# A two-batch decoder layer per core: batch 1's normalisation moved to GpSimd, its chain one block earlier, fills of q, G and y in other blocks, and the quantisation of batch 0 on VectorE

## The edit

The widths of the blocks become 200, four of 234 and two of 232 in each batch row, with as many queries as before. Batch 1's second normalisation goes from VectorE to GpSimd, and T2, q, part of g and y go to other blocks or slots. The copy of G is issued behind the row sums and their reciprocals. The third normalisation of batch 0 stays on GpSimd but moves into the loop, its quantisation goes to VectorE behind the transpose, in the form that batch 1 already had, and T3, F and a head group move from the tail into the last block. ScalarE makes the feed forward's weights. The head groups of `yh` are cut otherwise, and the first two blocks' maxima and scores are issued in another order. The diff, its core:

```diff
@@ -37,15 +37,15 @@
     NT = NCH * P
     GROUP = 4 * S
     NG = Q // GROUP
-    WIDTHS = [[200, 200, 240, 240, 240, 240, 240], [240, 240, 240, 240, 240, 200, 200]]
-    NB, WIDEST, SLOT = len(WIDTHS[0]), 240, 256
+    WIDTHS = [[200, 234, 234, 234, 234, 232, 232], [232, 232, 234, 234, 234, 234, 200]]
+    NB, WIDEST, SLOT = len(WIDTHS[0]), 234, 256
     BLOCKS = [(b, sum(WIDTHS[b][:k]), WIDTHS[b][k]) for b in range(B) for k in range(NB)]
     LASTB = B * NB - 1
     TRIOS, EACH, PAIRS = 3, 4, NCH // 2
     FULL_RING, RING, LOW_RING = 4, 6, 4
     LEAD, APART, PIECES, PW = 3, 2, 3, 482
     PIECE_AT = [0, PW, NK - PW]
-    YHEADS = [(0, 3), (3, 6), (6, 9), (9, 12), (12, 14), (14, 16)]
+    YHEADS = [(0, 3), (3, 6), (6, 9), (9, 11), (11, 14), (14, 16)]
     T_PARTS = [slice(0, 8 * P), slice(8 * P, NT)]
     KB = 4 * DC // P
     PARTS = 4
...
...
@@ -232,19 +229,20 @@
         def put(g, slot, what, n, j, area):
             FILLS[g][slot].append((what, n, j, area))
 
-        for g, what in ((1, "S"), (2, "PT"), (3, "AO"), (5, "T2")):
+        for g, what in ((1, "S"), (2, "PT"), (3, "AO"), (4, "T2")):
             put(g, FIRST, what, 1, 0, WHOLE)
         put(1, SECOND, "q", 0, 2, OUT)
         put(2, SECOND, "q", 0, 3, WHOLE)
-        for g, j in ((4, 0), (8, 2)):
-            put(g, FIRST, "g", 0, j, OUT)
-            put(g, FIRST, "g", 0, j + 1, WHOLE)
-        for g, j in ((6, 0), (7, 1), (9, 2), (10, 3)):
+        for g, j in ((4, 0), (7, 2)):
+            put(g, SECOND, "g", 0, j, OUT)
+            put(g, SECOND, "g", 0, j + 1, WHOLE)
+        for g, j in ((5, 0), (6, 1), (8, 2), (9, 3)):
             put(g, FIRST, "q", 1, j, WHOLE)
-        put(10, SECOND, "y", 0, 0, OUT)
+        put(11, SECOND, "y", 0, 0, OUT)
         for j, g in enumerate((11, 12, 13)):
             put(g, FIRST, "yh", 1, j, WHOLE)
-        put(13, LATER, "yh", 1, 3, WHOLE)
+        for what, n, j in (("T3", 0, 0), ("F", 0, 0), ("yh", 1, 3)):
+            put(13, LATER, what, n, j, WHOLE)
 
 
         USES, AREA = [], []
...
@@ -266,7 +264,7 @@
                 use_of("pv", g - 1, 0, OUT)
             if APART <= g + 1 <= LASTB:
                 use_of("mt", g + 1, 0, WHOLE)
-        TAIL = [("T3", 0, 0, OUT), ("F", 0, 0, OUT), ("yh", 1, 4, WHOLE), ("yh", 1, 5, WHOLE), ("T3", 1, 0, OUT), ("F", 1, 0, WHOLE)]
+        TAIL = [("yh", 1, 4, OUT), ("yh", 1, 5, WHOLE), ("T3", 1, 0, OUT), ("F", 1, 0, WHOLE)]
         for item in TAIL:
             use_of(*item)
         USE = {item: use for use, item in enumerate(USES)}
@@ -401,10 +399,6 @@
             load_T(1)
             load_N(1)
 
-            freed(sp, USE["g", 0, 3])
-            for i, row, rows, k, to in STACKED:
-                sp.dma_start(G_st[to:to + rows, k, :, :], G[row:row + rows, 4 * i:4 * i + 4, 0:D]).then_inc(gst_in_s, 16)
-
             sp.wait_ge(o_evac, NB)
             sp.dma_start(sums[:, :], o_sb[0][DC:DC + 1, :].rearrange("p (h s) -> p h s", h=SP)).then_inc(sums_in_s, 16)
             for i, row, rows, k, to in STACKED:
@@ -414,9 +408,12 @@
             sp.wait_ge(recip_done, 1)
             sp.dma_start(rrow.rearrange("(h s) -> h s", h=SP), rsums[:, :]).then_inc(rrow_in_s, 16)
             sp.wait_ge(rrow_in_s, 16)
+            freed(sp, USE["g", 0, 3])
             for i, row, rows, k, to in STACKED:
                 sp.dma_start(r_st[to:to + rows, k, :],
                              rrow[i * GROUP:(i + 1) * GROUP].rearrange("(a q) -> a q", a=1).to_broadcast([rows, GROUP])).then_inc(rst_in_s, 16)
+            for i, row, rows, k, to in STACKED:
+                sp.dma_start(G_st[to:to + rows, k, :, :], G[row:row + rows, 4 * i:4 * i + 4, 0:D]).then_inc(gst_in_s, 16)
             for n in range(B):
 
                 freed(sp, USE["F", n, 0])
@@ -501,25 +498,15 @@
                 nc.gpsimd.tensor_tensor(out=pr_lo[:, i % LOW_RING, 0:each, 0:width], in0=full[:, i % FULL_RING, 0:each, 0:width],
                                         in1=pr_hi[:, i % RING, 0:each, 0:width].bitcast(F32), op=ALU.subtract).then_inc(pool_lo_done, 1)
 
-            def ffn_input(n):
-
-                if n == 0:
-                    power(2, 0)
-                else:
-                    pool.wait_ge(xn3_done, 1)
+            def normalize(i, n, dst, x, done):
+
+                power(i, n)
+                pool.wait_ge(rstd_done[i], n + 1)
+                nc.gpsimd.tensor_scalar(dst, x, mv[i][n][:, 0:1], rs[i][n][:, :], ALU.subtract, ALU.mult).then_inc(done, 1)
+
+            def ffn_residual(n):
+
                 nc.gpsimd.tensor_tensor(out=x2b[n][:, :], in0=x2[n][:, :], in1=fb_bc[:, :], op=ALU.add).then_inc(x2b_done, 1)
-
-            def quantize(n):
-
-                pool.wait_ge(rstd_done[2], n + 1)
-                chain.link(nc.gpsimd.tensor_scalar(xq[n][:, :], x2[n][:, :], mv[2][n][:, 0:1], rs[2][n][:, :], ALU.subtract, ALU.mult))
-                chain.link(nc.gpsimd.tensor_scalar(xneg[:, :], xq[n][:, :], scl[0:S, 3:4], 0.0, ALU.mult, ALU.min))
-                chain.link(nc.gpsimd.tensor_scalar(xq[n][:, :], xq[n][:, :], scl[0:S, 3:4], 0.0, ALU.mult, ALU.max))
-                chain.link(nc.gpsimd.tensor_scalar(xq[n][:, :], xq[n][:, :], QMAX, None, ALU.min))
-                chain.link(nc.gpsimd.tensor_tensor(out=xq[n][:, :], in0=xq[n][:, :], in1=xneg[:, :], op=ALU.add))
-                chain.link(nc.gpsimd.tensor_scalar(xq[n][:, :], xq[n][:, :], -QMAX, MAGIC, ALU.max, ALU.add))
-                nc.gpsimd.tensor_scalar(xq[n][:, :], xq[n][:, :], MAGIC, scl[0:S, 2:3], ALU.subtract,
-                                        ALU.mult).then_inc(xd_done, 1)
 
             def ones_head():
 
@@ -541,13 +528,17 @@
             split_N(0)
 
             for g in range(LASTB + 1):
+                if g == 3:
+                    normalize(1, 1, xn[1][:, :], x1[1][:, :], xn2_done)
+                elif g == 12:
+                    normalize(2, 0, xq[0][:, :], x2[0][:, :], xd_done)
+                    ffn_residual(0)
                 for p in range(TRIOS):
                     low(g, p)
                 if g == 1:
                     padding(1)
                     last_ones(1)
                 elif g == 3:
-                    power(1, 1)
                     split_T(1)
                 elif g == 5:
                     split_N(1)
@@ -555,16 +546,13 @@
                     pool.wait_ge(ffn_in_s, 16 * 4)
                     for n in range(B):
                         residual(n)
-                elif g == 8:
+                elif g == 9:
 
                     pool.wait_ge(ost_in_s, 16 * len(STACKED))
                     pool.wait_ge(rst_in_s, 16 * len(STACKED))
                     nc.gpsimd.tensor_tensor(out=o_st, in0=o_st, in1=r_st, op=ALU.mult).then_inc(on_done, 1)
-                elif g == 10:
-                    ffn_input(0)
-            pool.wait_ge(scl_done, 1)
-            quantize(0)
-            ffn_input(1)
+            pool.wait_ge(xn3_done, 1)
+            ffn_residual(1)
 
         @block.scalar
         def _(act):
@@ -681,6 +669,10 @@
             high_q(0, 1)
             high_N(0, 1)
 
+            def evacuated_first(g):
+
+                return g == LASTB or any(area == OUT for *_, area in FILLS[g][SECOND])
+
             for g in range(LASTB + 1):
                 take_row(g)
                 if g == 0:
@@ -689,7 +681,7 @@
                 elif g == 1:
                     for p in range(1, TRIOS):
                         high(0, p)
-                elif g == LASTB or OUT in [item[3] for item in FILLS[g][FIRST]]:
+                elif evacuated_first(g):
                     evacuate(g - 2)
                 for j in range(PAIRS):
                     exps(g, j)
@@ -697,18 +689,19 @@
                         for what, n, i, _ in FILLS[g][(FIRST, SECOND)[j // 2]]:
                             if what == "q":
                                 high_q(n, i)
-                    if j == 1 and any(item[0] == "y" for item in FILLS[g][SECOND]):
-                        evacuate(g - 2)
                     if g == LASTB and j % 2:
                         high(g, j // 2)
-                if 2 <= g < LASTB and not any(item[0] in ("g", "y") for slot in FILLS[g] for item in slot):
+                if g >= 2 and not evacuated_first(g):
                     evacuate(g - 2)
-                for what, n, i, _ in FILLS[g][FIRST]:
+                for what, n, i, _ in FILLS[g][SECOND]:
                     if what == "g":
                         take("g", i)
                 if g < LASTB:
                     for p in range(TRIOS if g > 0 else 1):
                         high(g, p)
+                if g == 8:
+                    act.wait_ge(ffn_in_s, 16 * 4)
+                    nc.scalar.activation(wffn_int[:, :], tern[:, :], ACT.Copy, bias=-1.0).then_inc(wffn_done, 1)
                 if g == 1:
                     self_exp(1)
                 if 1 <= g < 3:
@@ -738,7 +731,7 @@
                     nc.vector.bn_aggr(mv[i][n][:, :], st[i][n][:, :]).then_inc(stats_done[i], 1)
```

(117 more changed lines are left out.)

## What the kernel has to compute

```python
x = x + self_attention(layernorm(x), wq, wk, wv)        # S = 100, D = 128, causal, with rope
x = x + cross_attention(layernorm(x), ctx)               # ctx: 1444 x 96 for each batch row
x = x + ffn(layernorm(x), ternary_weight, bias, act_scale)

def cross_attention(x, ctx):                             # h = 16 heads of 64
    q = (x @ Wq).reshape(B, Nq, h, dh)
    k = (ctx @ Wk).reshape(B, Nk, h, dh)
    v = (ctx @ Wv).reshape(B, Nk, h, dh)
    attn = softmax(einsum('bqhd,bkhd->bhqk', q, k) * dh ** -0.5)
    return einsum('bhqk,bkhd->bqhd', attn, v).reshape(B, Nq, h * dh) @ Wo + bo

def ffn(x, w, bias, act_scale):
    scale = maximum(act_scale, 1e-5)
    x_int = clip(round(x / scale), -127, 127)
    return einsum('bsi,oi->bso', x_int * scale, w - 1.0) + bias
```

## Where the time went without the edit

| | before |
|---|---|
| median of 3 runs | 185.09 us (184.89 to 185.17) |
| profiled execution | 185.08 us, span of its slowest core 183.3 us |
| spans of the eight cores | 174.5 to 183.3 us |
| TensorE matmul busy | 165.0 us (90%) |
| TensorE weight load busy | 154.5 us (84%) |
| VectorE busy | 97.6 us (53%) |
| ScalarE busy | 105.3 us (57%) |
| GpSimd busy | 120.4 us (66%) |

### One profiled run, no edit

One profiled execution on the slowest core, in us unless ns is written; L12 is line 12 of the kernel. 1 busy time (PEld: TensorE's weight loads), 2 busy tenths in 40 slices (PEclk: granted clock), 3 DMA queues, 4 the chain that ended last, 5 costly groups with the idle time before them and its releaser, 6 DMA issues.

```text
span 183.3 us, 3568 instructions; the slowest of 8 cores (174.5 to 183.3 us)
## 1 busy us (share of the span) xinstructions
PE 165.0 (90%) x1355; PEld 154.5 (84%) x1355; DVE 97.6 (53%) x198; ACT 105.3 (57%) x198; POOL 120.4 (66%) x102
## 2 busy tenths in 40 slices
PE   7889999999999949997997999759979999999994
PEld 5668889898989849996996989659979999998883
DVE  2689726465743964414514697145116483837553
ACT  5427679596967827327527569436148394839510
POOL 2718959959599990596483773910994969599500
PEclk9999999999999995598599999995899999999999
DMA  5995440000000000000000002634000000000000
GB/s 106 240 249 191 129 126 6 0 2 0 4 2 4 0 0 0 4 0 0 0 0 4 0 0 57 161 96 134 0 5 0 0 4 0 0 0 4 0 15 11
DMA packets 5578, 7.10 MB, mean 39 GB/s; under 512 B 1218, under 2 KB 4506, under 8 KB 5562
## 3 DMA queue, kind: packets, MB, share of 16 engines
q1 hardware_dynamic: 5562, 6.88, 14.2%
HBM read 5.36 MB, written 0.11 MB: 30 GB/s over the span
## 4 chain that ended last, share of the span: by engine, by line
PE 71%; DVE 12%; DMA 7%; issue 3%; SPq 3%; ACT 3%; DVEq 0%; ACTq 0%
PE banks L1181 30%; PE banks L1268 23%; DMA wqk<-in_wqk 5%; DVE neg_cols L912 4%; PE banks L1229 3%; PE banks L1061 3%; DMA sums<-o_sb 2%; PE banks L1137 2%; DVE xn L754 2%; PE banks L1108 2%; SPq L406 2%; PE banks L1173 2%; PE banks L1240 2%; PE banks L1097 2%; PE banks L1039 1%
## 5 line engine op out<-in xcount | busy, mean ns | idle before, releaser
L501 POOL TENSOR_TENSOR pr_lo<-full,pr_hi 128x960 fp32r<-128x960 f32 (+3 forms) x39 | 77.6, 2002 | 31.2 <-ACT pr_hi L662 24.4
L654 ACT ACTIVATE full<-banks 128x480 f32<-128x480 f32 (+1 forms) x84 | 42.5, 555 | 20.5 <-PE banks L1181 19.7
L1181 PE MATMUL banks<-q_hi,cT_hi 96*128 96x240 f32 (+1 forms) x168 | 36.1, 299 | 6.0 <-DVE q_lo L785 5.9
L662 ACT ACTIVATE pr_hi<-full 128x960 fp32r<-128x960 f32 (+1 forms) x42 | 37.9, 974 | 0.1
L1181 PE MATMUL banks<-q_lo,cT_hi 96*128 96x240 f32 (+1 forms) x168 | 35.9, 298 | 0.0
L1181 PEld LDWEIGHTS banks<-q_hi,cT_hi 96*128 96x128 f32 x168 | 28.6, 212 | 6.6 <-issue 3.4
L1181 PE MATMUL banks<-q_hi,cT_lo 97*128 97x240 f32 (+1 forms) x168 | 30.7, 292 | 0.4 <-ACT q_hi L645 0.4
L1268 PE MATMUL banks<-pr_hi,cN_hi 128*97 128x240 f32 (+1 forms) x168 | 29.1, 287 | 0.0
L1181 PEld LDWEIGHTS banks<-q_lo,cT_hi 96*128 96x128 f32 x168 | 28.7, 214 | 0.0
L1268 PE MATMUL banks<-pr_hi,cN_lo 128*96 128x240 f32 (+1 forms) x154 | 27.1, 285 | 0.0
L1268 PE MATMUL banks<-pr_lo,cN_hi 128*97 128x240 f32 (+1 forms) x154 | 26.8, 281 | 0.0
(11 more groups left out here) (155 smaller groups left out, 186.2 us busy)
## 6 DMA issues: line engine op xcount, KB each, us to landing
cN_raw<-in_ctx SPq DMA_DIRECT2D x2, 528.0 KB
wqk<-in_wqk SPq DMA_DIRECT2D x2, 448.0 KB, 7.5
wvo<-in_wvo SPq DMA_DIRECT2D x2, 448.0 KB, 9.8
cT_raw<-in_ctxT SPq DMA_DIRECT2D x1, 576.0 KB, 4.7
cT_raw<-in_ctxT SPq DMA_DIRECT2D x1, 384.0 KB, 9.7
G_st<-G SPq DMA_DIRECT2D x2, 192.0 KB, 3.9
wqk<-o_sb SPq DMA_DIRECT2D x2, 150.0 KB, 2.4
wvo<-rrow SPq DMA_DIRECT2D x2, 150.0 KB, 2.7
```

The costliest lines, as they stand in the source:

```text
L501: nc.gpsimd.tensor_tensor(out=pr_lo[:, i % LOW_RING, 0:each, 0:width], in0=full[:, i % FULL_RING, 0:each, 0:width], in1=pr_hi[:, i % RING, ...
L654: nc.scalar.activation(full[:, i % FULL_RING, two_of, 0:width], scores_at[:, j, :, 0:width], ACT.Exp, scale=float(DH) ** -0.5).then_inc(ex ...
L662: nc.scalar.activation(pr_hi[:, i % RING, :, 0:width], full[:, i % FULL_RING, :, 0:width], ACT.Copy).then_inc(hi_done, 1)
L1181: mm = nc.tensor.matmul(scores_at[:, j, i, 0:width], keys[b][0:keys_rows, a * P:(a + 1) * P], queries[b][0:keys_rows, at:at + width], star ...
```

## Expected

TensorE was taken to set the pace, each of its waits lengthening the span. From 185.1 us, 9.9 of waits and 8 of clock came off: 167.2, trimmed to 166.5 us where no core keeps a dip; range 162 to 173.

## Timing with the edit

Change in run time: -11.9%.

The kernel took 161.91 us (161.83 to 163.62, 4 runs), and the kernel before, on the same chip, 184.99 us (183.44 to 185.17): 23.1 us less. Some executions of a kernel are slower than others, with a lower clock on some cores, so the ratio is taken from the fast ones alone: it is 0.881, with a 95% interval of 0.870 to 0.893 (the two medians give 0.875). On three other chips the kernel before took 179.57 to 186.74 us in 21 executions; even the quickest of them is 16 us above the slowest of the kernel after.

The account below looks back on a forecast made before the run.

Parts of the forecast that it names:

- The waits, forecast at 9.9 us: TensorE's waits on the slowest core: 5.9 us for q's low halves, 2.9 for column maxima, 1.1 before y; all removed.
- The stretch with batch 1's normalisation: TensorE's wait for batch 1's column maxima, behind VectorE's 4.15 us normalisation; moving that off VectorE was to save 2.9 us.
- The three in which q had been late: TensorE's waits in three places for q's low halves; filling q one block before it is needed was to save 5.9 us.
- VectorE held off by GpSimd: Batch 1's normalisation on VectorE took 4.15 us, elsewhere 0.35; with GpSimd busy all the while, VectorE was taken as held off.
- The clock, forecast at 8 of 11.9 us: Slowest core's clock 0.935, fastest 0.980; 11.9 us counted as lost, 8 taken back since one core may keep a dip.
- The reason that the step gave for the dips: The prediction said the clock dips begin behind TensorE's waits, so without waits most dips should go.
- the evacuation ahead of y: TensorE's 1.1 us wait on the slowest core for ScalarE's evacuation before y; evacuating earlier was to remove it.
- The quantisation on VectorE, 1 us saved and 1 us given back: Last block: T3, F, third head group avoid VectorE, 1 us saved; quantisation before VectorE's last low halves, 1 us given back.
- The widths: Blocks of 234 instead of 240 columns, the total unchanged: evens the blocks, worth nothing by itself.

## Looking back

### Why the prediction was right in its direction and too small

The kernel became 23.1 us faster (184.99 to 161.91 us), where 18.6 us were forecast. In what follows q stands for the queries with the key weights folded in, G for the output weights with the value weights folded in, y for the output of batch 0's cross attention, and a `row` for the small matmuls that put the maxima of a block in place.

**The main cause: waits of TensorE, and the clock that they cost.** With idle matmuls put where TensorE waited, y one block later and GpSimd's product for y behind the next block's low halves, the kernel before took 173.06 us instead of 185.12 us, at a granted clock of 1.000 on all eight cores, though batch 1's normalisation still took 4.08 us and q was as late as ever. So about 12 of the 23.1 us are clock. The other 11 us (173.06 - 161.91) are the waits themselves, gone as idle time. The share of the clock depends on the execution: against the quickest of seven executions of the kernel before on that chip, 181.78 us, the filled kernel gains 8.7 us. An estimate from the trace of before agrees with the split: span times granted clock is 171.0 to 172.3 us on each of its eight cores, whose spans lie between 174.5 and 183.3 us, and the filled kernel's spans at full clock are 170.4 to 171.3 us.

**The waits, forecast at 9.9 us.** Too small by 1.3 us: 11.2 us went. Of the two kernels that run at full clock, the kernel before with its waits filled and the kernel after, the stretches from one row of maxima to the next (TensorE's `row`) can be set side by side. The stretch with batch 1's normalisation, between these two rows in the filled kernel and these two in the kernel after, shrank from 12.95 to 9.76 us, 3.2 us (2.9 forecast):

```profile
54.63 0.28 PE L1246 MATMUL banks<-ident_r,neg_cols 128*1 128x128 f32 x2
67.58 0.28 PE L1246 MATMUL banks<-ident_r,neg_cols 128*1 128x128 f32 x2
```

```profile
53.68 0.28 PE L1226 MATMUL banks<-ident_r,neg_cols 128*1 128x128 f32 x2
63.44 0.28 PE L1226 MATMUL banks<-ident_r,neg_cols 128*1 128x128 f32 x2
```

The three in which q had been late shrank from 10.95, 10.97 and 11.19 us to 9.43, 9.58 and 9.45, together 4.7 us. I had put 5.9 us down for them, which was read on the slowest core, where part of the path ran at half clock; on the fastest core of the kernel before the same waits were 4.7 us. Put back alone into the kernel after, the late q cost 3.5 to 4.2 us on cores that stayed at full clock. What the sum missed is smaller: the fill of G in the second slot (10.20 to 9.45 us), the maxima's new order at the start (6.87 to 6.16 us), and the two stretches around y (9.55 to 8.67 and 12.86 to 12.04 us).

**VectorE held off by GpSimd.** Right. When GpSimd was made to stand still during VectorE's normalisation, the operation took 0.34 us instead of 4.15 us on the same engine (4.06 to 4.15 us on the eight cores of the kernel before). The stretch from row to row around it, read on a core with full clock there in each kernel, shrank from 12.93 to 10.18 us. In the trace of before the operation began at 61.98 us and ended at 66.13, and GpSimd's timeline of before shows what ran meanwhile:

```profile
61.60 4.43 POOL L501 TENSOR_TENSOR pr_lo<-full,pr_hi 128x960 fp32r<-128x960 f32 x2
66.21 0.69 POOL L499 TENSOR_TENSOR pr_hi<-full,pr_hi 36x240 fp32r<-36x240 f32 x1 [0.17 <-POOL pr_lo L501]
```

The Trainium skill, page "SBUF — State Buffer", section "Who interferes with whom", says that VectorE's `tensor_scalar` can enter a mode that takes a port pair shared with GpSimd, and that the one that issues second then blocks in full until the first has finished. The trace agrees that it blocks; it shows more than one instruction's worth, though: the operation stayed out while GpSimd ran two operations in a row, and ended only in GpSimd's pause of 0.17 us behind them. The measurement decides. That it is this port pair which VectorE waited for is argued and not shown. Not every `tensor_scalar` is held off. In the same trace one with a single column took 0.15 us in the middle of two such GpSimd operations:

```profile
145.08 0.15 DVE L745 TENSOR_SCALAR ve<-mv 100x1 f32<-100x1 f32 x1
140.99 4.47 POOL L501 TENSOR_TENSOR pr_lo<-full,pr_hi 128x960 fp32r<-128x960 f32 x2 [2.60 <-ACT pr_hi L662]
```

From which width on it is held off was not tried.

**The clock, forecast at 8 of 11.9 us.** This is the term that was mis-sized. The forecast held 4 us back because the slowest of eight cores might keep a dip, a stretch at the lower of the two clocks. None did in the profiled execution: the eight clocks of after are 0.999 and 1.000, and all 11.9 us came back. Those 3.9 us and the 1.3 us of the waits are the 5.2 us by which the terms, 17.9 us together, fell short of 23.1 us. A dip has not become impossible: in one of four executions one core had 0.989, and the time was 163.62 us, and with the old block widths one of four executions took 166.28 us with a core at 0.969. The profiled executions of these two kernels have no single wait over 0.8 us; where the dips of the others began is open. The reason that the step gave for the dips, that they begin behind the waits, was right and is shown both ways for the waits of this kernel. With the waits filled the clock stayed at 1.00 on all cores up to a wait that was left, and fell to 0.50 behind it; with that filled in too there was no dip. Adding one wait to the kernel after brought the dips back: 4.7 us of waiting, with y one block early, gave 169.0 us and 0.98 to 0.99 on every core. With q late again, and waits of only 1.3 to 1.5 us, one core had 1.000 and another 0.979 in the profiled execution, and in another execution three had 1.000 and one 0.94; the time was 171.3 us. Why a core with the same waits dips or not is open. The Trainium skill, page "TensorE: Matmul & The Clock Gate", section "Part 1: The HAM clock gate", says that the gate knows two rates, 1.2 and 2.4 GHz. The trace agrees: behind a wait 12 matmuls fit in 2 us at a granted 0.50, and 21 at 1.00.

**What the forecast did not see: moves that guard against the next wait.** The forecast had 1.1 us for the evacuation ahead of y, and nothing for y's later block or for the later place of GpSimd's product for y. The trace of before shows no more. Once the blocks run ahead, both moves matter: with y back in block 10 TensorE waits 4.7 us and the kernel takes 169.0 us; with the product back behind block 8 GpSimd holds up the low halves of block 9, TensorE waits 3.7 us and it takes 169.2 us. Each move is worth 7 us in the kernel after, the wait and the clock behind it together. They keep the gain rather than make it, and they are not to be added up. The copy of G behind the row sums belongs to the same chain; its place was not tried alone.

**The quantisation on VectorE, 1 us saved and 1 us given back.** The end is as long as it was: from the last row of maxima to the end it took 19.85 us in the filled kernel, which has the old order, and 19.58 us in after. VectorE's four operations behind the transpose take 0.2 to 0.3 us each while GpSimd is quiet.

**The widths.** Nothing, as forecast: with 200 and 240 wide blocks the kernel after took 162.06 us.

### What to carry to other kernels

Where TensorE sets the pace, a wait of it can cost more than its length: one wait of 2.9 us taken away brought 9.0 us in the median and 5.1 us between the quickest executions, so look at the granted clock behind each wait and at the spread between cores before pricing it. A cheap test tells the two costs apart: fill the waits with matmuls that nobody reads and see what comes back. And when several waits go at once, follow the chains of transfers that do not get faster with the blocks, since they are what TensorE meets next.

### What the runs showed of the hardware

- A VectorE `tensor_scalar` of 100x128 from SBUF to SBUF took 0.34 us with GpSimd silent, and 4.06 to 4.15 us, on all eight cores of the kernel before, while GpSimd ran two `tensor_tensor` operations of 128x960 back to back; it did not get in between the two. One of 100x1 took 0.15 us beside two such operations.
- The same three waits of 1.3 to 1.5 us left one core at a clock of 1.000 and another at 0.979 in one execution, 163.2 and 166.3 us of span; in another execution of that kernel the range was 1.000 to 0.94, 163.2 to 172.9 us. In four kernels the profiled execution has one long wait on every core, of 2.7 to 5.3 us, and no other of more than about 1 us; every core of every execution of them had a clock of 0.99 or less. They are the kernel after with y one block early, the kernel after with GpSimd's product for y one block early, and the kernel before with its first four waits filled, with y in its old block or one block later, and the product early in both.
- In the kernel before with all its long waits filled, whose profiled execution has no single wait over 0.9 us, every core of four executions had 1.000.
- Adding 70 matmuls that compute nothing, with two reorderings, made the kernel before 12.1 us faster in the median.
